# First attention's scores as 32-row products over four banks, and the weight parts moved behind the first norm, in a fused hybrid block

### What is the reference?

```python
def lightning_attn(q, k, v, slopes, block=64):          # 16 heads of 16
    intra_decay = where(diff >= 0, exp(-slopes * diff), 0)
    def body(S, xs):
        qb, kb, vb = xs
        scores = einsum('bhid,bhjd->bhij', qb, kb) * intra_decay
        o_intra = einsum('bhij,bhjd->bhid', scores, vb)
        o_inter = einsum('bhid,bhde->bhie', qb * q_decay, S)
        S_new = blk_decay * S + einsum('bhjd,bhje->bhde', kb * k_decay, vb)
        return (S_new, o_intra + o_inter)

def attn_a(x):                                            # x is [4, 512, 256]
    qkv = x @ Wqkv + bqkv
    return lightning_attn(q, k, v, slopes) @ Wout + bout

def ffn(x):                                               # 256 -> 1024 -> 256
    w_up = ((w_up_q - 7.5) * repeat(w_up_scale, 64, axis=1)).T
    y1 = x @ w_up + b_up + x @ w_up_lora_a @ w_up_lora_b
    x2 = relu(y1)
    w_down = ((w_down_q - 7.5) * repeat(w_down_scale, 64, axis=1)).T
    return x2 @ w_down + b_down + x2 @ w_down_lora_a @ w_down_lora_b

x = x + attn_a(layernorm(x))
x = x + ffn(layernorm(x))
x = x + attn_b(layernorm(x))                              # random-feature attention
x = x + ffn(layernorm(x))                                 # the same ffn weights
```

### Which lines change?

The scores of one slot and one head group become one fill of a four-bank PSUM tensor: four products, each of 32 feature rows (two heads) into a bank of its own, against `q_alone`, which holds q twice, once with the odd heads' rows zero and once with the even heads'. There are 8 such fills in place of 12 products. The bias of the values is added by a matmul of ones with a row of the `lora` table, so ScalarE moves the values to `v_pad` in place of VectorE's addition. ScalarE makes the four copies of q; the ten of ScalarE and the two of GpSimd fall away. Parts 3 to 7 of the weights are dequantised behind the norm that precedes the feed-forward, in between its products, and the order of the programs follows. The cast of `lora` is split between ScalarE and VectorE.

```diff
-        T, M, S, O = bank[0:2], bank[2:4], bank[4:6], bank[6:8]
+        quad = ctx.enter_context(nc.psum_tensor("quad", [P, 4 * 512], F32))
+        in_quad = [quad[:, 512 * r:512 * (r + 1)] for r in range(4)]
+        T, M, S, O = bank[0:2], in_quad[0:2], in_quad[2:4], bank[2:4]
...
+        FILLS = [(sl, g, sl * 256, 256) for g in range(KT) for sl in (0, 1)] + [(sl, g, (2 * g + sl - 2) * P, P) for g in range(KT) for sl in (2, 3)]
...
         def times_decays(dve, i):
             sl, g, h0, nh, nq = GROUPS[i]
+            _, _, c0, width = FILLS[fill_of(i)]
             h = g * HG + h0
-            return dve.tensor_tensor(probs[:, i % 4, :].rearrange("p (h q) -> p h q", h=nh), S[i % 2][:, :].rearrange("p (h q) -> p h q", h=nh),
-                                     decay[:, h:h + nh, 0:nq], ALU.mult)
+            banks = quad[:, :].rearrange("p (r c) -> p r c", r=4)[:, h0 // 2:(h0 + nh) // 2, c0:c0 + width]
+            return dve.tensor_tensor(probs[:, i % 4, :].rearrange("p (r e q) -> p r e q", e=2, q=nq), banks.rearrange("p r (e q) -> p r e q", e=2),
+                                     decay[:, h:h + nh, 0:nq].rearrange("p (r e) q -> p r e q", e=2), ALU.mult)
...
-PART_BANKS = [S, S] + [T] * 6
+PART_BANKS = [S, O] + [T] * 6
...
 GpSimd:
             causal(0)
+            causal(1)
             pool.wait_ge(s["qT_ready"], 2)
-            for h0, h1 in ((0, 4), (4, POOL_HEADS)):
-                pool.tensor_tensor(q_heads[:, 1, h0:h1, :], qT[:, 1, :].unsqueeze(1).broadcast_to([P, h1 - h0, NQ]),
-                                   head_mask[:, h0:h1].unsqueeze(2).broadcast_to([P, h1 - h0, NQ]), ALU.mult).then_inc(s["mask_pool"], 1)
-            causal(1)
...
 ScalarE:
-            for hh in range(HG):
-                act.activation(q_heads[:, 0, hh, :], qT[:, 0, :], ACT.Copy, scale=head_mask[:, hh:hh + 1]).then_inc(s["mask_act"], 1)
+            def each_alone(g):
+                for parity in range(2):
+                    act.activation(q_alone[:, g, parity, :], qT[:, g, :], ACT.Copy, scale=cst[:, C_PARITY + parity:C_PARITY + parity + 1]).then_inc(s["q_alone"], 1)
+            def values_moved(pair):
+                act.wait_ge(s["v_proj"], pair + 1)
+                for sl in (2 * pair, 2 * pair + 1):
+                    act.activation(v_blocks(sl, 0, H), T[pair][:, (sl % 2) * D:(sl % 2) * D + D].rearrange("p (a b d) -> p a b d", b=2, d=HD),
+                                   ACT.Copy).then_inc(s["v_ready"], 1)
+            each_alone(0)
+            each_alone(1)
+            values_moved(0)
+            values_moved(1)
...
 VectorE:
-                dve.tensor_tensor(v_blocks(sl, 0, H), T[sl // 2][:, (sl % 2) * D:(sl % 2) * D + D].rearrange("p (a b d) -> p a b d", b=2, d=HD),
-                                  row[:, W_BV:W_BV + D].rearrange("p (a b d) -> p a b d", b=2, d=HD), ALU.add).then_inc(s["v_ready"], 1)
             part(1)
...
-            part(2)
+            for i in range(4):
+                decayed(i)
             states_begin()
-            decayed(0)
-            decayed(1)
             states_sums()
-            decayed(2)
-            decayed(3)
             states_first()
             decayed(4)
-            part_scaled(3)
+            decayed(5)
             states_second()
-            decayed(5)
-            part_whole(3)
             decayed(6)
             decayed(7)
+            part(2)
+            decayed(8)
             attended_low(0)
-            dve.wait_ge(s["dn_in"], 16)
-            part_scaled(4)
-            part_whole(4)
-            part_scaled(5)
+            decayed(9)
             attended_low(1)
-            part_whole(5)
-            decayed(8)
+            decayed(10)
+            decayed(11)
             dve.wait_ge(s["xb0"], 2)
             residual(0)
-            decayed(9)
             residual(1)
             for t in range(2):
                 statistics("x1_ready", x1[t], t, t + 1)
             inverse_std(2, range(2))
             normalise("1", x1, range(2))
-            decayed(10)
-            decayed(11)
-            part_scaled(6)
-            part_whole(6)
+            dve.wait_ge(s["dn_in"], 16)
+            part(3)
             split_lo("1", KT, slice(0, OWN), features(O[0]))
+            part(4)
             attended_low(2)
-            part_scaled(7)
-            part_whole(7)
             attended_low(3)
+            part(5)
             residual(2)
             statistics("x1_ready", x1[2], 2, 3)
-            hidden_low("0")
+            hidden_rest(dve, "0", 0)
+            part(6)
+            hidden_rest(dve, "0", 1)
             inverse_std(3, range(2, 3))
             normalise("1o", x1, range(2, 3))
+            part(7)
+            hidden_rest(dve, "0", 2)
+            hidden_rest(dve, "0", 3)
...
 TensorE:
+            def scores(f):
+                sl, g, c0, width = FILLS[f]
+                pe.wait_ge(s["q_alone"], 2 * g + 2)
+                if f == 0:
+                    pe.wait_ge(s["dequantised"], 1)
+                    pe.wait_ge(s["k_dec"], SLOTS)
+                elif f in (2, 4):
+                    pe.wait_ge(s["probs_ready"], 2 * f)
+                for r in range(4):
+                    rows_ = slice(32 * r, 32 * r + 32)
+                    ins = pe.matmul(in_quad[r][:, c0:c0 + width], slot_keys(kT[rows_, g, :], sl), q_alone[rows_, g, :, QSLICE[sl]], start=True, stop=True)
+                ins.then_inc(s["scores_ready"], 1)
...
-            def scores(i):
-                pe.matmul(S[i % 2][:, :], slot_keys(kT[:, g, :], sl), q_heads[:, g, h0:h0 + nh, QSLICE[sl]],
-                          start=True, stop=True).then_inc(s["scores_ready"], 1)
...
-            scores(0)
-            scores(1)
-            part(3)
             scores(2)
             scores(3)
             values(0, 2)
-            scores(4)
-            scores(5)
-            scores(6)
             values(2, 2)
             from_states((0, 1), 0)
-            scores(7)
-            part(4)
             values(4, 2)
+            for f in range(4, 8):
+                scores(f)
             values(6, 2)
             from_states((0, 1), 1)
-            scores(8)
-            part(5)
-            scores(9)
+            part(3)
...
-            scores(10)
+            pe.wait_ge(s["x1_ready"], 2)
             values(8)
             values(9)
-            part(6)
             from_states((2, 3), 0)
-            scores(11)
+            values(10)
+            values(11)
+            from_states((2, 3), 1)
             transposes("1", O[0], (0, 1), 0)
-            values(10)
```

More of the change, by code:

```diff
@@ L54 @@
 C_LOW = C_TURN + TURNS
-C_SEL = C_LOW + 2
+C_PARITY = C_LOW + 2
+C_SEL = C_PARITY + 2
 SEL_TILES = KT + HT
@@ L83 @@
 BIAS_COLS = HT // 2 * P
+L_BV = BIAS_COLS
 WB = D + 2 * P
@@ L348, in pv_out @@
         def pv_out(sl, g):
-            return O[g][:, QSLICE[sl]] if sl < 2 else M[g][:, (sl - 2) * 64:(sl - 1) * 64]
-        PV_DONE = [(O[g][:, 0:OWN], g, slice(0, OWN)) for g in range(KT)] + [(M[g][:, 0:P], g, OTH) for g in range(KT)]
+            return O[g][:, QSLICE[sl]] if sl < 2 else O[1][:, OWN + g * P + (sl - 2) * 64:OWN + g * P + (sl - 1) * 64]
+        PV_DONE = [(O[g][:, 0:OWN], g, slice(0, OWN)) for g in range(KT)] + [(O[1][:, OWN + g * P:OWN + (g + 1) * P], g, OTH) for g in range(KT)]
         block = ctx.enter_context(nc.Block())
@@ L596, in hidden @@
                 act.activation(h_hi[:, ms, cols_], ps, ACT.Relu).then_inc(s[f"h_hi{k}"], 1)
-            hidden("0", 0)
+            act.wait_ge(s["tr1"], 1)
+            for kt in range(KT):
+                act.activation(xT_hi[:, kt, 0:OWN], features(O[0])[:, kt, :], ACT.Copy).then_inc(s["hi1"], 1)
+            weights_high(3)
+            weights_high(4)
+            hidden("0", 0)
+            weights_high(5)
+            hidden("0", 1)
+            act.wait_ge(s["v_proj"], 2)
+            act.wait_ge(s["wb_in"], 16)
+            for kt in range(KT):
+                act.activation(wb_hi[:, kt, :], wb_f[:, kt, :], ACT.Copy).then_inc(s["wb_hi"], 1)
+            deviations(3, 2, 3)
+            hidden("0", 2)
+            weights_high(6)
+            hidden("0", 3)
             weights_high(7)
-            for i in range(1, HIDDEN_GROUPS["0"]):
-                hidden("0", i)
-            deviations(3, 2, 3)
             act.wait_ge(s["tr1o"], 1)
@@ L736, in _, with lora_low @@
                               ALU.mult, ALU.add).then_inc(s["sel_r"], 1)
-            dve.wait_ge(s["lora_hi"], 1)
             dve.wait_ge(s["table_in"], 16)
-            for first, (c0, c1) in enumerate(((0, HID), (HID, L_ALL))):
+            dve.wait_ge(s["lora_in"], 16)
+            dve.tensor_scalar(lora_r[:, HID:L_ALL], lora_f[:, HID:L_ALL], 1.0, 0.0, ALU.mult, ALU.add).then_inc(s["lora_cast"], 1)
+            def lora_low(first, c0, c1):
                 dve.scalar_tensor_tensor(out=lora_r[:, c0:c1], in0=low(lora_r[:, c0:c1]), scalar=cst[:, C_LOW + first:C_LOW + first + 1], in1=lora_f[:, c0:c1],
```

(34 more changed lines are left out.)

71 lines of the change are left out of this document (23 added, 48 removed).

### What does the profiler show before the change?

How to read it: one execution, slowest core, us unless ns; L and a number is a source line. 1 busy time by engine, 2 the same in 40 slices (tenths; PEclk the granted TensorE clock), 3 DMA queues, 4 the chain that set the end, 5 groups by cost and what they waited for, 6 DMA issues and landing times.

```text
span 105.4 us, 2151 instructions; the slowest of 8 cores (103.3 to 105.4 us)
## 1 busy us (share of the span) xinstructions
PE 97.0 (92%) x844; PEld 81.1 (77%) x844; DVE 68.7 (65%) x173; ACT 49.0 (46%) x112; POOL 42.7 (41%) x40
## 2 busy tenths in 40 slices
PE   0997999859999999989999999999999999999990
PEld 0446898648443766649999999989999999899980
DVE  0594674966799969799455666493999367442301
ACT  4157899999600430454534043246499421244000
POOL 7005924999800999544499042000293000000000
PEclk9999999985999999999999999999999999999999
DMA  3999998993000020000000002000000000000011
GB/s 80 220 229 332 315 265 228 316 345 108 3 0 0 3 99 0 6 0 0 6 0 0 0 0 50 6 0 0 3 0 6 0 6 0 0 0 0 6 50 50
DMA packets 3034, 7.21 MB, mean 68 GB/s; under 512 B 464, under 2 KB 1360, under 8 KB 2768
## 3 DMA queue, kind: packets, MB, share of 16 engines
q1 hardware_dynamic: 3024, 7.07, 22.8%
HBM read 6.67 MB, written 0.26 MB: 66 GB/s over the span
## 4 chain that ended last, share of the span: by engine, by line
PE 68%; DMA 12%; DVE 10%; SPq 3%; issue 2%; ACT 1%; DVEq 0%
DMA up_f<-up_q 12%; PE bank L1017 9%; PE bank L1016 9%; PE bank L1015 9%; PE bank L1188 8%; PE bank L1031 4%; PE bank L1371 4%; PE bank L1203 3%; PE bank L1338 3%; PE bank L1052 2%; PE bank L1053 2%; PE bank L1259 2%; PE bank L1057 2%; PE bank L1212 2%; DVE attending L279 2%
## 5 line engine op out<-in xcount | busy, mean ns | idle before, releaser
L1188 PE MATMUL bank<-q_heads,kT 128*128 128x512 f32 x24 | 12.7, 634 | 0.0
L1015 PE MATMUL bank<-dn_hi,h_hi 128*128 128x256 f32 x40 | 11.6, 290 | 0.0
L1016 PE MATMUL bank<-dn_hi,h_lows 128*128 128x256 f32 x40 | 11.3, 282 | 0.0
L1017 PE MATMUL bank<-dn_lo,h_hi 128*128 128x256 f32 x40 | 11.2, 281 | 0.0
L346 DVE SCALAR_TENSOR_TENSOR h_lows<-bank,h_hi 128x512 fp32r<-128x512 f32 x10 | 6.8, 688 | 6.6 <-ACT h_hi L596 6.6
L596 ACT ACTIVATE h_hi<-bank 128x512 fp32r<-128x512 f32 x10 | 6.0, 598 | 9.2 <-PE bank L1017 7.4
L1015 PE MATMUL bank<-xT_hi,up_hi 128*128 128x256 f32 (+1 forms) x36 | 10.1, 280 | 0.0
L1017 PE MATMUL bank<-xT_lo,up_hi 128*128 128x256 f32 (+1 forms) x36 | 10.0, 279 | 0.0
L1016 PE MATMUL bank<-xT_hi,up_lo 128*128 128x256 f32 (+1 forms) x36 | 10.0, 279 | 0.0
L279 DVE TENSOR_TENSOR attending<-bank,decay 128x512 f32<-128x512 f32 x12 | 8.1, 685 | 1.0 <-PE bank L1188 0.8
L396 POOL TENSOR_TENSOR qkv_lo<-qkv_f,qkv_hi 128x256 fp32r<-128x256 f32 x6 | 5.2, 880 | 8.6 <-DVE xn L692 5.9
(11 more groups left out here) (188 smaller groups left out, 269.6 us busy)
## 6 DMA issues: line engine op xcount, KB each, us to landing
up_f<-up_q SPq DMA_DIRECT2D x1, 1024.0 KB, 12.6
dn_f<-dn_q SPq DMA_DIRECT2D x1, 1024.0 KB, 16.1
qkv_f<-wqkv SPq DMA_DIRECT2D x2, 384.0 KB, 5.2
attending<-lora SPq DMA_DIRECT2D x1, 768.0 KB, 8.0
row<-rows SPq DMA_DIRECT2D x1, 576.0 KB, 13.3
xin<-x SPq DMA_DIRECT2D x2, 256.0 KB, 3.0
qkv_f<-wb SPq DMA_DIRECT2D x1, 512.0 KB, 8.7
cst<-table SPq DMA_DIRECT2D x1, 320.0 KB, 8.8
```

The lines of the kernel that those rows point to most:

```text
L1015: pe.matmul(ps, a_hi, b_hi, start=start, stop=False)
L1016: pe.matmul(ps, a_lo, b_hi, start=False, stop=False)
L1017: return pe.matmul(ps, a_hi, b_lo, start=False, stop=stop)
L1188: pe.matmul(S[i % 2][:, :], slot_keys(kT[:, g, :], sl), q_heads[:, g, h0:h0 + nh, QSLICE[sl]], start=True, stop=True).then_inc(s["scores_r ...
```

### What were the times without the change?

| what | value |
|---|---|
| time, median of 2 | 108.39 us (108.36 to 108.42) |
| the profiled execution's own time | 107.48 us |
| its span on the slowest core | 105.4 us |
| spans of the 8 cores | 103.3 to 105.4 us |
| TensorE matmuls busy | 97.0 us, 92% |
| VectorE busy | 68.7 us, 65% |
| ScalarE busy | 49.0 us, 46% |
| GpSimd busy | 42.7 us, 41% |
| chain that ended last, by engine | TensorE 68%, DMA 12%, VectorE 10% |

### Did it help?

Change in run time: +3.6%.

The changed kernel takes 111.25 us (median; 110.72 to 113.95) against 107.96 us for the kernel before on the same chips: a ratio of 1.036, 95% interval 1.030 to 1.042. It is slower by 3.6%, where 104.2 us was forecast.

The account below looks back on a forecast made before the run. VectorE was taken to become the limit: xn 5.4 us earlier, 5.0 us of it getting through, less 0.8 us for clock and late parts, gives 4.2 us net and 104.2 us, with 102.0 to 106.6 in 8 of 10 cases.

Parts of the forecast that it names:

- The scores as 32-row products would cost about 2.7 us in place of 12.7: Attention scores on TensorE: 32 passes of 256 columns and 32 of 128, so some 10 us leave TensorE.
- VectorE becomes the limit: From about 21 to 46 us: VectorE keeps twelve decay products and the state updates, so it gains less than TensorE.
- the second norm's xn comes 5.4 us earlier: VectorE's sum up to xn at 44.7 us: bias additions, waits and parts 3 to 5 leave, two decay products join.
- the forecast's bias additions, parts and decay products: VectorE up to xn: loses bias additions (about 1.5 us) and parts 3 to 5 (3.7), gains two decay products (1.3).
- it was to fall by 1.5: VectorE up to xn: most waits on scores and weight scales go, about 1.5 us in all.
- Behind the norm only TensorE's extra products count: First feed-forward: TensorE takes three more pairs of part products (0.5 us each), gives up about 1 us of values and state products.
- close but likely: First feed-forward: part 7 with its high and low copies arrives before the down products reach tile 6.
- nothing later changes: Behind the first feed-forward's part products and part 7's arrival, the rest of the kernel stays as it was.
- GpSimd's load costs only GpSimd: Not written in the prediction, which gives no term for GpSimd.
- 0.8 us for a lower clock and late parts: Charge on the 5.0 us gain: a TensorE that waits more may lose clock, and parts may come late.
- The strongest way to a slower end: TensorE at half speed from scores through up projection: about 8 us more, ending near 111.5 us; slower given 0.05.

Follow-up runs that it names:

- altered order on VectorE: Changed kernel with hidden low parts 2 and 3 and weight part 7 made before the third tile's norm, ScalarE's order following: 111.41 us, ratio 1.038 to the kernel before.
- two repairs in the attention: Changed kernel with six filling products in TensorE's hole and ScalarE's wait for part 2 moved behind its attention-output copies: 109.58 us, ratio 1.027 to the kernel before.
- all the repairs: Changed kernel with parts 6 and 7 forward, two tiles' bias early on GpSimd, six filling products and ScalarE's order: 107.05 us, ratio 0.999 to the kernel before.

### Why was the prediction wrong?

The main cause: with the weight parts 3 to 7 behind the second norm, the last two (6 and 7) were made so late that GpSimd's queue of low copies and biases ended late, and everything between the second norm's xn (its normalised activations) and the third norm's took 23.7 us in place of 19.4 (medians of 8 cores). That is +4.3 us, as much as the span as a whole lost (+4.0 us); the rest of the kernel nets out. Two edits show it. With parts 6 and 7 brought forward the kernel went from a ratio of 1.036 to 1.023 and this stretch to 22.0 us. With only three GpSimd instructions moved ahead of the last low weight parts, on top of an altered order on VectorE that by itself had brought 0.2 us, the stretch went from 23.5 to 22.1 us, with part 7 as late as ever. With parts 6 and 7 forward, the bias early on GpSimd and two repairs in the attention, the stretch was 21.4 us and the ratio 0.999. So 2.3 of the 4.3 us are shown to be the late parts and the queue behind them. The other 2.0 us were not taken apart: in that last run TensorE is busy for 0.7 us more than in the kernel before and waits for 1.3 us more.

Point by point:

- **The scores as 32-row products would cost about 2.7 us in place of 12.7.** Right: from start to start the passes come every 0.054 us for 256 columns and 0.030 us for 128 at full clock, where 0.056 and 0.028 were forecast. As busy time, which holds the pipeline's tail of each group as the 12.7 us do, they took 3.5 us at full clock and 4.4 us as the clock was. The Trainium skill, TensorEngine Tiling (Array Packing), Key Properties, states that different tiles load weights and multiply in parallel; this trace agrees, as four 32-row passes start within 0.05 us of each other and 256 columns cost 0.054 us each time where a full-height pass took 0.21 us for as many.
- **VectorE becomes the limit, and the second norm's xn comes 5.4 us earlier.** That VectorE is the limit is right, and the sum failed: xn came 0.2 us earlier (medians 43.3 and 43.5 us). Up to xn, VectorE's busy time fell by 1.3 us (32.5 to 31.3) where the forecast's bias additions, parts and decay products make 3.9; and its idle time grew by 1.1 us (10.9 to 12.0) where it was to fall by 1.5. Two terms were put at nothing on the busy side. The cast of the `lora` table that moved to VectorE costs it 1.0 us. Two state instructions took 2.4 us for 1.0 us of work beside GpSimd's, which is read from the rows and was not tried by itself. On the idle side new waits came in place of the old. VectorE waited 1.6 us for the first scores, which stand on TensorE behind the first weight part and the products of the values; TensorE itself had waited 0.6 us for the cast table. Later VectorE waited 1.0 to 1.8 us for scores and 0.3 to 0.9 us for ScalarE's copy of the attention's output, which stood in ScalarE's program behind part 2, for which ScalarE was idle for 8 us. ScalarE had waited 7.1 us for a part in the same place in the kernel before, so it is not new, but TensorE's scores no longer filled that time. With ScalarE's order repaired and the clock held, the attention went from 20.0 to 17.9 us; by the cores that differ in one of the two, the clock is 0.6 us of that and ScalarE's order 1.5 us.
- **Behind the norm only TensorE's extra products count, part 7 is "close but likely", and nothing later changes.** This is the step that made the kernel slower. Part 7 was late: TensorE stood for 2.0 us inside the down products, for low parts of the hidden activations that VectorE made only behind part 7, and for 0.5 us more for the last low weight part (on the cores at full clock). And the step did not follow GpSimd, which works in the order of its program: the low copies of the second attention's weights and the bias that the feed-forward's result needs stand behind the last low weight part. In the kernel before that part ended 8.2 us behind xn, in the changed one 16.5 us. The bias then came 1.2 us after VectorE was ready for it.
- **GpSimd's load costs only GpSimd.** This was assumed without a word. While GpSimd runs back to back, VectorE's small instructions with two SBUF inputs, and the xn of the norm, end one by one with GpSimd's: 1.20 us for one column, 5.3 us for five instructions; with GpSimd's queue moved and VectorE's program the same, 2.6 us. The Trainium skill, SBUF — State Buffer, Who interferes with whom, states that a VectorE instruction with two SBUF inputs and a GpSimd instruction that reads SBUF exclude each other for a whole instruction, and that a `tensor_scalar` can do so in a two-port mode. By that rule the single-input `tensor_scalar` of xn is held only where it uses the second port pair as well; the trace has it held too (1.34 us for 0.41). For the others the trace agrees, and the decay products, whose first operand lies in PSUM, ran at 0.68 us beside GpSimd's instructions.
- **0.8 us for a lower clock and late parts.** In the attention the clock was at half speed for 3.4 us on two cores and for 6.8 us on six (32.0 to 38.8 us on the slowest, behind 3.4 us without a product), and on the slowest core alone again from 59.3 to 62.7 us. Cores with 3.4 us of it had an attention as long as cores at full clock (19.4 us); those with 6.8 us lost 0.6 to 1.2 us. The clock was a small term, as forecast, and the late parts were the large one. Filling TensorE's first hole did not keep the clock up by itself: behind a second hole of 2 us it fell on five of eight cores (with the altered order of VectorE as well, on six), and the kernel was not measurably faster.
- **The strongest way to a slower end** was given as 111.5 us by half clock through the up projection. That the time is near it is chance: the up products, 46 to 55 us, ran at full clock.

The time that left TensorE bought next to nothing. The first decay product came 2.6 us earlier, but VectorE had 2.1 us less to do ahead of it (the four bias additions and part 2 had left, the first state instructions stood behind it), and only 0.4 us is less waiting. In the attention VectorE had already been busy for 16.1 of 17.7 us in the kernel before, and it was busy for 17.0 us in the changed one. Put behind the norm, the parts lie on the way to the down products; even with all the repairs this stretch is 2.0 us longer than in the kernel before, most of the 2.6 us that were gained ahead of it.

### What carries over to other kernels?

When work moves later, follow it through every engine that handles it, to the last instruction that stands behind it in each engine's program, and not only to the engine that consumes it. A product made four times faster takes away the cover under which other engines worked: list what ran beneath it, ask where that goes, and ask first whether the engine beside it was already busy for nine tenths of the stretch. Before adding work to GpSimd's last stretch, look at which small VectorE instructions between two SBUF operands fall into the same time.

### What did the runs show of the hardware?

- VectorE instructions with two SBUF inputs advanced in lockstep with GpSimd's: five VectorE instructions (one of them the single-input xn of 256 columns), of which one takes 0.41 us and the others 0.16 to 0.22 us unheld, took 5.3 us beside five GpSimd instructions of 0.7 to 1.3 us. Not every small instruction is held: in the run with all repairs a single-input instruction of one column took 0.15 us, in the middle of two of GpSimd's that ran from 53.30 to 55.84 us (core 0).

```profile
54.84 0.15 DVE L706 TENSOR_SCALAR rs_h<-mv 128x1 f32<-128x1 f32 x1
```

- Behind 3.4 us without a product TensorE was granted half speed for 6.8 us on the changed kernel's slowest core, though it was busy through all but the first 0.5 us of them; 74 passes kept it busy for 6.0 us, against 4.2 us for as many at full clock. With six filling products in the hole the clock did not fall there, on any core. Behind a later hole of 2 us it fell on five of eight cores of that run and not on the other three.
